# A one-core attention, MLP and expert-lookup kernel: one hand-written list of all products, a bank for each, seven banks until the first scores

## Chip, cores and metric

The kernel runs on one core of a Trainium2 chip. The metric is the device time of one execution in microseconds. Everything is float32; the large products run in float32r, each as three products of a high and a low half.

## What is computed

For 1024 tokens of 256 values: `xn` is the layer norm of x, and the result is x plus three branches of `xn`.

```python
# linear attention with decay, 16 heads of 16
q, k, v = xn @ Wq, xn @ Wk, xn @ Wv            # q, k get rope, then elu + 1
beta = clip(sigmoid(xn @ Wg + bg), 0.8, 0.9995)
S = S * beta_t + outer(k_t, v_t);  z = z * beta_t + k_t
y_t = (q_t @ S) / (q_t . z + eps)              # then y @ Wo + bo
# expert lookup: product keys, 512 experts
queries = (xn @ W_q).reshape(2, n, 64); routing = queries @ keys     # two sides, 64 keys each
top 8 of each side -> 64 pair sums -> top 8 pairs -> softmax weights
experts = sum over the 8 chosen e of silu(xn . down_embed[e]) * weight[e] * up_embed[e]
# dense MLP
mlp = silu(xn @ gate_w) * (xn @ up_w) @ down_w     # 256 -> 1024 -> 256
```

## The kernel before

It is written engine by engine, each engine with its own list of instructions in a fixed order, and counting semaphores between them. TensorE is PE, VectorE DVE, ScalarE ACT, GpSimd POOL, the engine that issues most transfers SP. An engine never passes over an instruction that waits.

The names of the work: `xT` transposes one group of 128 normalised tokens (eight of them, `transpose_xn`, L621); `qk` t is queries and keys of token tile t (`queries_keys`, six matmuls of 512 columns, L612); `v` t the values and gates of tile t (`v_and_z`, six of 272 columns); `queries` and `routing` the two sides of the lookup (`queries`, L612, and `routing`, L635); `h` the products with all 512 expert rows (four per half of the tokens); `gate` and `up` the MLP (eight each per half); `pT` the transposes of the expert weights of one group (L773); `fin` the products that make the output of a group: eight with `down_w` (L786), two with `Wo` (L797), four with the up-embedding (L800).

The attention goes in eight chunks of 128 tokens. Of each chunk PE does Z (`denominators`, L707 and L710), T (`head_transposes`, L721), S (`scores`, L738), U (`chunk_update`, L748) and Y (`outputs`, L759 and L764). DVE does `key_sums` (L1023), `query_weights` (L1029 to L1035), four masks of scores (L1043), `chunk_sum` (L1052) and `advance_state` (L1064). POOL does `query_dot`, `query_scale` and `key_scale`; ACT does `copy_heads` and `copy_y`.

On DVE there are also `rope` (two products a tile, L886), `feature` (L892), `mlp` (the product of silu and up, L1015), and the lookup: `best` (L933), `best_at` (L938), `best_pairs` (L943), `mark_pairs` (L948), `indices`, `count_pairs`, `match_x` (L965), `sums`, `rank_y` (four times, L990 and L993), and `prob_mask` (L1005), eight per group:

```python
for i in range(NXI):      # NXI = 8
    one = v.tensor_scalar(prob[:, g % GPH, i, :], yrank[:, g, :], xcount[:, g, i:i + 1], xw[:, g, i:i + 1], ALU.is_le, ALU.mult)
```

PE's order up to the loop is: four transposes, qk 0, two transposes, qk 1, two transposes, queries of both sides, v 0 and 1, routing of both sides, v 2 to 7, qk 2 and 3, the transpose of the decay factors (`beta_transpose`, L670). Then comes a generated list ORDER: per half four `h`, eight pairs of gate and up, then per group three steps `fin0`, `fin1`, `fin2`; a chunk starts at every sixth entry. The products of the list use banks 0 to 2 in turn, and each waits until the reader of the third last one is done. Scores own banks 3 to 6. Bank 7 holds both Z (columns 0 to 255) and U (the same columns), so Z of chunk c waits for `chunk_sum` of chunk c-1.

DVE runs moments and scales of the layer norm, the low halves of `xn` and of weights, and then follows ORDER too. ACT normalises all eight groups (L470), takes high halves and applies silu and exp. ACT loads a function table when a function of another set follows (ACT_TABLE_LOAD). POOL splits the early weights and two of the four MLP blocks, rotates for rope (L348), scales and multiplies the masks with `yw` (L412).

Of the kernel before, what the change touches and what calls it, by code (L numbers as in the profile page):

```python
# [5 lines left out]
F32 = mybir.dt.float32  # L6
# [41 lines left out]
FRONT = 4  # L48
START, PERIOD = 6, 6


def main_order():

    order = []
    for half in range(HALVES):
        order += [("h", half * EC + e) for e in range(EC)]
        for m in range(MC):
            order += [("gate", half * MC + m), ("up", half * MC + m)]
        if half == 0:
            order += [("qk", FRONT), ("qk", FRONT + 1)]  # L60
        for i in range(GPH):
            order += [("fin0", half * GPH + i), ("fin1", half * GPH + i), ("fin2", half * GPH + i)]
            if half == 0 and i < 2:
                order.append(("qk", FRONT + 2 + i))
    return order


def place_order(order):

    places = []  # L70
    for kind, i in order:
        if kind == "fin0":
            places += [("pT", i), ("fin", i)] if i % GPH == 0 else [("fin", i)]
        elif kind == "fin1":
            places += [("pT", i + 1)] if i % GPH < GPH - 1 else []
        elif kind != "fin2":
            places.append((kind, i))
    return places


ORDER = main_order()
PLACES = place_order(ORDER)
PLACE_OF = {what: n for n, what in enumerate(PLACES)}
# [13 lines left out]
def build(nc, x, w_qk, w_vr, w_gu, w_de, w_down, w_ue, w_o, bg, bo, consts, out):  # L97
# [4 lines left out]
    with ExitStack() as ctx:  # L102
# [22 lines left out]
        ROPES = 2  # L125
# [47 lines left out]
        de_sb = sil[:, :, :]  # L173
# [47 lines left out]
        def con(name):  # L221
# [7 lines left out]
            std_ready rstd_ready shift_ready xn_ready xnT_done xnT_hi xnT_lo qk_w_hi qk_w_lo vr_w_hi vr_w_lo gu_hi gu0_lo gu1_lo gu2_lo gu3_lo  # L229
            qr_done qrT_ready route_done route_ready z_ready zb_ready zexp_ready zden_ready zrec_ready beta_ready  # L230
            betaT_done decT_ready dec_done dec_ready rdec_ready endcol_ready enddec_done enddec_ready qk_done v_done v_ready
# [3 lines left out]
            beyond1_ready xw_ready prob0_ready prob2_ready prob_ready zc_done zt_ready qz_ready densum_ready den_ready  # L235
            qscale_ready qs_ready tr_done k_ready qp_ready qm_ready s_done sc_ready u_done upd_ready state_ready y_done yT_ready
            gate_done up_done silu_ready mlp_ready h_done h_ready pT_done coef_ready fin_done xb_ready fin_ready
# [9 lines left out]
        V_BANKS = (6, 7, 4)  # L247

        def steps(n):
            return [(c, n - START - PERIOD * c) for c in range(NT) if 0 <= n - START - PERIOD * c <= 8]  # L250

        def place(kind, i):
            return bank[PLACE_OF[kind, i] % 3]

        def wait_place_free(eng, kind, i):

            n = PLACE_OF[kind, i]
            if n < 2:
                eng.wait_ge(S["qrT_ready"], n + 1)
                return  # L260
            if n == 2:
                eng.wait_ge(S["route_ready"], 1)
                return
            was, j = PLACES[n - 3]
            if was == "gate":
                eng.wait_ge(S["silu_ready"], j + 1)
            elif was == "up":
                eng.wait_ge(S["mlp_ready"], j + 1)
            elif was == "h":
                eng.wait_ge(S["h_ready"], j + 1)  # L270
            elif was == "qk":
                eng.wait_ge(S["ropeAB_ready"], 2 * j + 2)
            elif was == "pT":
                eng.wait_ge(S["coef_ready"], j + 1)
            else:
                eng.wait_ge(S["fin_ready"], j + 1)
# [10 lines left out]
        def _(sp):  # L287
            def x_in(T):
                sp.dma_start(work[:, T * 2 * HID:(T + 1) * 2 * HID], x[:, T * 2 * HID:(T + 1) * 2 * HID]).then_inc(S[f"x{T}_in"], 16)

            def gate_up_in(w):
                sp.dma_start(stage(w), w_gu[:, w, :].rearrange("p (k n) -> p k n", k=KC)).then_inc(S[f"gu{w}_in"], 16)
# [7 lines left out]
            sp.dma_start(early[:, b:N_EARLY], w_vr).then_inc(S["vr_in"], 16)  # L300
            gate_up_in(0)
            gate_up_in(1)
            gate_up_in(2)
            gate_up_in(3)
            sp.dma_start(de_sb.rearrange("p k n -> p (k n)"), w_de).then_inc(S["de_in"], 16)
            sp.dma_start(headrows, consts[:, n_rope:n_const]).then_inc(S["headrows_in"], 16)
# [5 lines left out]
            for T in range(NG // 2):  # L312
                sp.wait_ge(S["u_done"], T + 1)
                sp.dma_start(phi[:, T, :], x[:, T * 2 * HID:(T + 1) * 2 * HID]).then_inc(S[f"x_again{T}"], 16)
# [6 lines left out]
        def _(pool):  # L321
            g = nc.gpsimd
            g.dma_start(ident, consts[:, 0:P]).then_inc(S["ident_in"], 16)
# [3 lines left out]
            g.memset(ones, 1.0).then_inc(S["ones_ready"], 1)  # L327
            g.memset(vpad[:, :, :, D:2 * D], 0.0).then_inc(S["v_zero"], 1)

            def weights_hi():  # L330
                pool.wait_ge(S["qk_in"], 16)
                at = slice(early_at(WQK), early_at(WVG))
                g.tensor_copy(early_p[:, HI, at], early[:, at]).then_inc(S["qk_w_hi"], 1)
# [4 lines left out]
            def weights_lo():  # L338
                pool.wait_ge(S["vr_w_hi"], 1)
                at = slice(early_at(WVG), early_at(KEYS))  # L340
                g.tensor_tensor(early_p[:, LO, at], early[:, at], early_p[:, HI, at].bitcast(F32), ALU.subtract).then_inc(S["vr_w_lo"], 1)
# [66 lines left out]
            def probabilities(q):  # L408
# [3 lines left out]
                g.tensor_tensor(prob[:, b], prob[:, b], yw[:, q].unsqueeze(1).broadcast_to([P, NXI, NKEY]), ALU.mult).then_inc(S["prob2_ready"], 1)  # L412
# [10 lines left out]
            weights_lo()  # L423
            rotate(0)
            split_weights(pool, g, 0)
            rotate(1)
            split_weights(pool, g, 2)
            weight_exponents()
            rotate(2)
            rotate(3)  # L430
            key_scale(0)
            pair_sums()
            key_scale(1)
            for n, (kind, i) in enumerate(ORDER):
                for c, step in steps(n):
# [4 lines left out]
                    if step == 3 and 2 <= c + 1 < NT:  # L440
                        key_scale(c + 1)
                if kind == "qk":
                    rotate(i)
                if n == 4:
                    weigh_pairs()
                if n == 7:
                    count_x()
                if n == 12:
                    scale_xw()
                if n in (18, 20, 22, 24):  # L450
                    probabilities((n - 18) // 2)
                if n in (38, 41, 44, 47):
                    probabilities(GPH + (n - 38) // 3)
                if n in (15, 21, 36, 46):
                    add_bias((15, 21, 36, 46).index(n))
# [4 lines left out]

# [777 lines left out]
```

## Time and profile before

| | us |
|---|---|
| median of 3 runs | 207.18 (206.96 to 208.73) |
| profiled execution | 208.51 |
| span of its trace, first to last instruction | 206.7 |
| PE busy in it | 181.2 |
| DVE, POOL, ACT busy | 136.1, 69.7, 62.8 |

The span is what the trace shows; the execution's time lies 1.8 us around it.

### The profile page before, as it was taken

The numbers are of one execution on the slowest core, as the hardware profiler recorded it, in microseconds if no ns is written. First come the engines' busy times: TensorE is split into PE (matmuls) and PEld (weight loads), VectorE is DVE, ScalarE is ACT, GpSimd is POOL, SyncE is SP. The second block draws the span as 40 slices with busy tenths as digits, with TensorE's granted clock in tenths as the row PEclk, the third lists the DMA queues.
The fourth block names the chain that finished last, engine by engine and source line by source line (L and its number), as shares of the span: only waits on it lengthen the run. The fifth ranks groups of instructions, "written<-read, shape, count | busy, mean of one in ns | idle before, by whom it ended". The sixth has DMA issues, their size and how long they took to land.

```text
span 206.7 us, 3165 instructions
## 1 busy us (share of the span) xinstructions
PE 181.2 (88%) x1144; PEld 146.3 (71%) x1144; DVE 136.1 (66%) x353; ACT 62.8 (30%) x135; POOL 69.7 (34%) x83
## 2 busy tenths in 40 slices
PE   0297995799779999985799999999999999999994
PEld 0155993578557777864688778878787787888993
DVE  1698679599997479999886851299788745321200
ACT  2458995373131131341022201325113133000000
POOL 7253939243630441567233224015227310000000
PEclk9999999579969999999579999999999999999999
DMA  5999300000001001001000110000000000000101
GB/s 128 329 419 411 115 6 0 0 0 0 0 0 44 10 2 56 0 0 51 3 0 0 57 48 2 36 18 0 0 3 0 0 0 3 0 0 3 51 2 51
DMA packets 3648, 9.54 MB, mean 46 GB/s; under 512 B 449, under 2 KB 721, under 8 KB 3505
## 3 DMA queue, kind: packets, MB, share of 16 engines
q1 hardware_dynamic: 3456, 8.93, 11.5%
q0 software_dynamic: 176, 0.41, 1.0%
q8 instruction: 9, 0.15, 0.3%
q14 instruction: 7, 0.05, 0.1%
HBM read 8.29 MB, written 1.05 MB: 45 GB/s over the span
## 4 chain that ended last, share of the span: by engine, by line
PE 64%; DVE 22%; POOL 4%; issue 4%; ACT 3%; DMA 2%; SPq 0%; DVEq 0%; POOLq 0%; ACTq 0%
PE bank L612 25%; PE bank L786 12%; PE bank L800 6%; DVE prob L1005 4%; PE bank L738 4%; PE bank L764 4%; PE bank L797 3%; DMA work<-x 2%; PE bank L707 2%; PE bank L748 2%; PE bank L721 2%; PE bank L710 2%; DVE tops L938 2%; PE bank L759 1%; DVE phi L892 1%
## 5 line engine op out<-in xcount | busy, mean ns | idle before, releaser
L786 PE MATMUL bank<-down,mid 128*128 128x256 f32 x128 | 29.4, 380 | 0.0
L612 PE MATMUL bank<-xnT,gate_p 128*128 128x512 f32 x96 | 26.8, 416 | 0.0
L786 PEld LDWEIGHTS bank<-down,mid 128*128 128x128 f32 x128 | 24.7, 196 | 2.5 <-issue 0.2
L612 PE MATMUL bank<-xnT,up_p 128*128 128x512 f32 x96 | 25.5, 401 | 0.0
L1005 DVE TENSOR_SCALAR prob<-yrank,xcount,xw 128x64 f32<-128x64 f32 x64 | 23.9, 444 | 0.0
L612 PE MATMUL bank<-early_p,xnT 128*128 128x512 f32 (+1 forms) x96 | 22.6, 389 | 0.3 <-ACT yrank L490 0.3
L1043 DVE TENSOR_TENSOR early<-bank,cst 128x512 f32<-128x512 f32 x32 | 20.4, 682 | 2.1 <-PE bank L738 2.1
L612 PEld LDWEIGHTS bank<-xnT,up_p 128*128 128x128 f32 x96 | 18.0, 188 | 3.9
L612 PEld LDWEIGHTS bank<-xnT,gate_p 128*128 128x128 f32 x96 | 17.8, 197 | 4.2 <-DVE mid L1015 0.5
L1015 DVE TENSOR_TENSOR mid<-sil,bank 128x512 f32<-128x512 f32 x16 | 10.9, 684 | 13.5 <-PE bank L612 11.0
L362 POOL TENSOR_TENSOR qz<-phi,zt 128x256 f32<-128x256 f32 x8 | 8.1, 1015 | 34.2 <-DVE zt L1023 34.2
L612 PEld LDWEIGHTS bank<-early_p,xnT 128*128 128x128 f32 x96 | 17.1, 212 | 3.2 <-ACT yrank L490 0.5
L512 ACT ACTIVATE sil<-bank 128x512 f32<-128x512 f32 x16 | 9.6, 598 | 28.7 <-PE bank L612 28.7
L348 POOL TENSOR_TENSOR ropeA<-ropeA,phi 128x256 f32<-128x256 f32 x16 | 12.6, 811 | 16.3 <-DVE phi L886 16.3
L1077 DVE TENSOR_TENSOR phi<-bank,phi 128x256 f32<-128x256 f32 x8 | 3.4, 423 | 20.9 <-PE bank L800 20.9
L800 PE MATMUL bank<-ue,coef 128*128 128x256 f32 x64 | 15.1, 379 | 0.0
L612 PE MATMUL bank<-xnT,deT 128*128 128x512 f32 x48 | 14.4, 453 | 0.0
L369 POOL TENSOR_TENSOR phi<-phi,qscale 128x256 f32<-128x256 f32 x8 | 6.7, 839 | 21.1 <-DVE qscale L1035 21.1
L1071 DVE TENSOR_TENSOR coef<-bank,work 128x512 f32<-128x512 f32 x8 | 5.5, 687 | 12.6 <-PE bank L773 12.6
L800 PEld LDWEIGHTS bank<-ue,coef 128*128 128x128 f32 x64 | 12.2, 190 | 1.6
L530 ACT ACTIVATE yT<-bank 128x256 f32<-128x256 f32 x8 | 3.1, 386 | 32.5 <-PE bank L764 32.5
L621 PE MATMUL bank<-cst,xn 128*128 128x128 f32 x16 | 4.5, 400 | 9.6 <-ACT xn L470 9.2
(132 smaller groups left out, 303.8 us busy)
## 6 DMA issues: line engine op xcount, KB each, us to landing
work<-x SPq DMA_DIRECT2D x4, 256.0 KB, 6.8
prob<-w_gu SPq DMA_DIRECT2D x2, 512.0 KB, 10.3
mid<-w_gu SPq DMA_DIRECT2D x2, 512.0 KB, 11.4
down<-w_down SPq DMA_DIRECT2D x1, 1024.0 KB, 14.1
phi<-x SPq DMA_DIRECT2D x4, 256.0 KB, 3.1
out<-phi SPq DMA_DIRECT2D x4, 256.0 KB, 2.0
early<-w_vr SPq DMA_DIRECT2D x1, 528.0 KB, 9.6
early<-w_qk SPq DMA_DIRECT2D x1, 512.0 KB, 6.8
```

The source lines that it names most:

```text
L348: g.tensor_tensor(a[:, :, s, :], a[:, :, s, :], b[:, :, 1 - s, :], ALU.add).then_inc(S["rot_ready"], 1)
L362: g.tensor_tensor(qz[:], phi[:, c, 0:HID], zt[:, c % 2], ALU.mult).then_inc(S["qz_ready"], 1)
L369: g.tensor_tensor(qq, qq, qscale[:, c % 2].unsqueeze(2).broadcast_to([P, HEADS, D]), ALU.mult).then_inc(S["qs_ready"], 1)
L512: a.activation(sil[:, u % 2], place("gate", u)[:], ACT.Silu).then_inc(S["silu_ready"], 1)
L612: mm = t_.matmul(out_, lhs(a), rhs(b), start=i == 0, stop=i == n - 1)
L738: mm = t_.matmul(bank[3 + tile][:, u * 2 * P:(u + 1) * 2 * P], k_plain(c)[at, u, :], q_masked(c)[at, u, :, :].rearrange("p o n -> p (o n)" ...
L764: mm = t_.matmul(bank[6][TILE * tile:TILE * tile + TILE, u * P:(u + 1) * P], vpad[:, c, 4 * u + tile, o * D:o * D + TILE], sc[:, tile // 2 ...
L786: t_.matmul(o, mid[:, m, group_cols(g, HT)], down[:, m, :], start=m == 0, stop=False)
L800: mm = t_.matmul(o, coef[:, g % 2, e, :], ue[:, e, :], start=False, stop=e == EC - 1)
L1005: one = v.tensor_scalar(prob[:, g % GPH, i, :], yrank[:, g, :], xcount[:, g, i:i + 1], xw[:, g, i:i + 1], ALU.is_le, ALU.mult)
L1015: v.tensor_tensor(mid[:, u % MC, :], sil[:, u % 2], place("up", u)[:], ALU.mult).then_inc(S["mlp_ready"], 1)
L1043: v.tensor_tensor(sc[:, half, b, :].rearrange("p (i n) -> p i n", n=P), bank[3 + tile][:].rearrange("p (i n) -> p i n", n=P), con("causal" ...
```

## The change

All products after the front stand in one text, ORDER_TEXT, each with a letter and a number (k qk, h, g gate, u up, r queries, t routing, p pT, d the eight products with `down_w`, o the other six of a group). A table gives each a bank: entries 0 to 13 take the oldest of banks 0 to 6, later ones the oldest of 0 to 2. The lists of the other engines hang on places of that text (AT), and the chunks start at given places: Z at Z_AT, T at T_AT, S and U two entries after T, Y four after, the state five after. Queries and routing move from ahead of the values into the text; qk 2 comes ahead of the values, values get four banks, qk 3 goes into the text. Z gets columns 256 to 511 of bank 7, U keeps 0 to 255, and each still waits for the reader of the one before it. The decay factors use bank 7 alone.

The eight mask instructions of a group become one of 128x512 without the factor `xw`; POOL multiplies by it in an instruction of its own. The output of a group is added in two steps on DVE (`add_down`, then `finish`), since d and o have a bank each. DVE normalises groups 0, 1, 3, 5 and 7, ACT 2, 4 and 6. The high half of the q and k weights goes from POOL to ACT, the low half of the value and routing weights from POOL to DVE. The q and k weights are loaded second, `ident` from ACT's queue, the expert rows (`w_de`) ahead of the MLP weights and into `yT` in place of `sil`; x and the MLP weights lie in blocks in memory. `ropeA` has three slots in place of two.

```diff
+FRONT = 3
+ORDER_TEXT = """h0 k3 r0 g0 r1 g1 t0 u0 u1 t1 h1 g2 g3 h2 h3 u2 g4 u3 k4 g5 u4 k5 u5 g6 u6 g7 u7 k6 d0 d1 d2 p0 o0 p1 k7 p2 o1
+o2 g8 p3 h4 d3 u8 u9 g9 h5 h6 h7 u10 g10 o3 u11 g11 g12 g13 g14 u12 u13 u14 g15 u15 p4 d4 o4 p5 p6 d5 d6 o5 o6 p7 d7 o7"""
+Z_AT = (11, 13, 22, 26, 33, 38, 45, 53)
+T_AT = (16, 20, 25, 29, 37, 42, 50, 56)
+MANY_BANKS = 14
+AT = dict(best0=5, best1=8, best_at0=10, best_at1=13, best_pairs=13, mark_pairs=15, indices=15, match_x=18, sums=20, rank_y=(18, 24, 25, 29), prob_mask=(30, 31, 32, 34, 39, 41, 46, 50), pair_sums=10, exponents=9, weigh=17, count_x=20, scale_xw=28, prob=(31, 32, 33, 37, 42, 45, 46, 52), bias=(19, 28, 39, 48), window=19, gate_decay=0, beta_T=4, scan=2, decay_T=6, dec=5, keep=2, scale0=5, scale1=5, gu2_hi=0, gu3_hi=2, gu2_lo=5, gu3_lo=4, feature3=7)
+LAG = dict(rope=0, mlp=4, feat=4)
...
+    for n, what in enumerate(w for w in ORDER):
+        allowed = (0, 1, 2) if n >= MANY_BANKS else (0, 1, 2, 3, 4, 5, 6)
+        b = min(allowed, key=lambda b: age[b])
...
             x_in(0)
+            sp.dma_start(early[:, a:b], w_qk).then_inc(S["qk_in"], 16)
             x_in(1)
-            sp.dma_start(early[:, a:b], w_qk).then_inc(S["qk_in"], 16)
...
+                pool.wait_ge(S["xw_ready"], 1)
+                g.tensor_tensor(prob[:, b], prob[:, b], xw[:, q].unsqueeze(2).broadcast_to([P, NXI, NKEY]), ALU.mult).then_inc(S["prob2_ready"], 1)
...
             root(0)
-            normalise(0)
-            normalise(1)
+            early_hi()
+            xnT_hi(0)
+            xnT_hi(1)
             root(1)
...
             copy_v(0)
+            features(0)
             copy_v(1)
-            features(0)
-            copy_route(0)
-            copy_route(1)
             copy_v(2)
             copy_v(3)
             copy_v(4)
             features(1)
-            weights_hi(3)
+            weights_hi(1)
             copy_v(5)
...
+            for t in range(FRONT):
+                transpose_xn(2 * t)
+                transpose_xn(2 * t + 1)
+                queries_keys(t)
+            for g in range(2 * FRONT, NT):
                 transpose_xn(g)
...
             moments(0)
             variances(0)
-            moments(1)
             scales(0)
-            variances(1)
-            scales(1)
-            early_lo()
+            normalise(0)
+            normalise(1)
             xnT_lo(0)
             xnT_lo(1)
+            early_lo()
+            moments(1)
+            variances(1)
             moments(2)
+            scales(1)
...
             scales(3)
+            normalise(7)
+            vr_lo()
             xnT_lo(4)
             xnT_lo(5)
-            rope(0)
             xnT_lo(6)
             xnT_lo(7)
+            rope(0)
             rope(1)
+            rope(2)
+            embed_lo()
+            feature(0)
             split_weights(dve, v, 1)
...
-                for i in range(NXI):
-                    one = v.tensor_scalar(prob[:, g % GPH, i, :], yrank[:, g, :], xcount[:, g, i:i + 1], xw[:, g, i:i + 1], ALU.is_le, ALU.mult)
-                one.then_inc(S["prob0_ready"], 1)
+                v.tensor_tensor(prob[:, g % GPH], yrank[:, g].unsqueeze(1).broadcast_to([P, NXI, NKEY]),
+                                xcount[:, g].unsqueeze(2).broadcast_to([P, NXI, NKEY]), ALU.is_le).then_inc(S["prob0_ready"], 1)
...
+            def add_down(g):
+                dve.wait_ge(S["d_done"], g + 1)
+                dve.wait_ge(S["xb_ready"], g // 2 + 1)
+                v.tensor_tensor(fin[:, g], place("down", g)[:, 0:HID], fin[:, g], ALU.add).then_inc(S["fa_ready"], 1)
```

## Rows read from the trace of the kernel before

**Rows 1.** The page: PE's share, then DVE and PE's granted clock in 40 slices.

```profile
PE 181.2 (88%) x1144; PEld 146.3 (71%) x1144; DVE 136.1 (66%) x353; ACT 62.8 (30%) x135; POOL 69.7 (34%) x83
...
DVE  1698679599997479999886851299788745321200
...
PEclk9999999579969999999579999999999999999999
```

**Rows 2.** Waits of PE: its line, whom it waited for, total us, times, longest.

```profile
PE bank L621 <- ACT xn L470: 9.2, 2, 8.1
PE bank L707 <- DVE upd L1052: 3.5, 1, 3.5
PE bank L721 <- POOL phi L369: 3.0, 1, 3.0
PE bank L670 <- DVE yrank L906: 2.3, 1, 2.3
```

**Rows 3.** Stretches: busy us of PE, PEld, DVE, ACT, POOL, then PE's granted clock.

```profile
42.40:73.20 30.80, 27.78 (x156) 21.77 (x155) 25.40 (x98) 8.72 (x17) 12.33 (x13) 0.92 0.03 9
95.00:99.00 4.00, 0.91 (x5) 0.45 (x3) 4.00 (x12) 0.00 (x0) 2.29 (x4) 0.95 0.10 37
99.00:105.40 6.40, 5.97 (x26) 4.82 (x30) 5.66 (x10) 0.00 (x0) 1.65 (x1) 0.50 0.01 3
106.10:203.80 97.70, 97.12 (x662) 80.46 (x658) 51.01 (x115) 19.87 (x43) 20.47 (x27) 1.00 0.03 12
160.10:167.60 7.50, 7.44 (x63) 5.92 (x64) 5.54 (x14) 0.98 (x2) 1.85 (x3) 1.00 0.00 0
```

**Rows 4.** Timeline of the first 25 us: start, us, engine, line, count.

```profile
8.09 1.09 PE L621 MATMUL bank<-cst,xn 128*128 128x128 f32 x4 [8.09 <-ACT xn L470]
8.48 1.04 POOL L333 CAST early_p<-early 128x1024 fp32r<-128x1024 f32 x1 [3.81 <-DMA early<-w_qk]
9.56 1.23 DVE L924 TENSOR_TENSOR early_p<-early,early_p 128x1024 fp32r<-128x1024 f32 x1
11.59 2.90 PE L612 MATMUL bank<-early_p,xnT 128*128 128x512 f32 x6
19.66 3.04 PE L612 MATMUL bank<-xnT,early_p 128*128 128x512 f32 x12 [1.49 <-DVE xnT L874]
```

**Rows 5.** Groups by line and shape: count, busy us, mean ns of one.

```profile
L1005 DVE TENSOR_SCALAR prob<-yrank,xcount,xw 128x64 f32<-128x64 f32 x64 | 23.9, 444 | 0.0
L965 DVE TENSOR_TENSOR xmatch<-xi,cst 128x512 bf16<-128x512 f32 x1 | 0.7, 689 | 0.0
L412 POOL TENSOR_TENSOR prob<-prob,yw 128x512 f32<-128x512 f32 x8 | 10.6, 1328 | 4.7 <-DVE prob L1005 4.7
L993 DVE TENSOR_REDUCE yrank<-ymatch 128x128 f32<-128x1024 bf16 x4 | 4.9, 1220 | 0.1
L933 DVE MAX8 tops<-route 128x8 f32<-128x64 f32 x16 | 2.1, 202 | 0.0
L886 DVE TENSOR_TENSOR phi<-bank,recur 128x512 f32<-128x512 f32 x8 | 5.4, 679 | 0.0
L1077 DVE TENSOR_TENSOR phi<-bank,phi 128x256 f32<-128x256 f32 x8 | 3.4, 423 | 20.9 <-PE bank L800 20.9
```

**Rows 6.** Timeline of DVE, two groups of masks: start, us, line, shape, count.

```profile
73.25 1.88 DVE L1005 TENSOR_SCALAR prob<-yrank,xcount,xw 128x64 f32<-128x64 f32 x8
...
85.63 4.06 DVE L1005 TENSOR_SCALAR prob<-yrank,xcount,xw 128x64 f32<-128x64 f32 x8
```

**Rows 7.** Chain that ended last, four pieces: start, us, product, matmuls.

```profile
181.74 0.44 PE bank L773 x4
182.18 0.87 PE bank L797 x4
183.05 1.73 PE bank L800 x8
184.77 3.45 PE bank L786 x16
```

More of the change, by code:

```diff
@@ L46 @@
 PASSES = ((HI, HI), (HI, LO), (LO, HI))
[L48 to L65, printed above, removed]
@@ new lines, with early_places, bank_table @@
+LAG = dict(rope=0, mlp=4, feat=4)
+def early_places():
+    out = []
+    for t in range(FRONT):
+        out += [(("xT", 2 * t), 2 * t % 3), (("xT", 2 * t + 1), (2 * t + 1) % 3), (("qk", t), 3 + t)]
+    for g in range(2 * FRONT, NT):
+        out.append((("xT", g), g % 3))
+    for t in range(NT):
+        out.append((("v", t), (6, 7, 4, 5)[t % 4]))
+    return out
+def bank_table():
+    used, bank_of, was = {}, {}, {}
+    for what, b in early_places():
+        bank_of[what], was[what], used[b] = b, used.get(b), what
+    age = {b: n for n, b in enumerate((0, 1, 2, 3, 6, 7, 4, 5))}
+    for n, what in enumerate(w for w in ORDER):
+        allowed = (0, 1, 2) if n >= MANY_BANKS else (0, 1, 2, 3, 4, 5, 6)
+        b = min(allowed, key=lambda b: age[b])
+        age[b] = 100 + n
+        bank_of[what], was[what], used[b] = b, used.get(b), what
+        if n < MANY_BANKS:
+            last = dict(used)
+    return bank_of, was, last
@@ L85 @@
+BANK_OF, WAS_IN, LAST_EARLY = bank_table()
+BANK7 = [what for n in range(len(ORDER)) for what in [("Z", c) for c in range(NT) if Z_AT[c] == n] + [("U", c) for c in range(NT - 1) if T_AT[c] + 2 == n]]
 CONST_PARTS = [("ident", P), ("xno", NXI * TOPK), ("chunkcol", NT), ("parity", 2), ("key32", NKEY), ("rank1", TOPK), ("causal", P),
@@ L255, in wait_place_free, with wait_read @@
[L255 to L259, printed above, removed]
-                return
[L261 to L265, printed above, removed]
+            return bank[BANK_OF[kind, i]]
+        def wait_read(eng, what):
+            if what is None:
+                return
+            kind, j = what
+            if kind == "xT":
+                eng.wait_ge(S["xnT_lo"], j + 1)
+            elif kind == "v":
+                eng.wait_ge(S["z_ready"], j + 1)
+            elif kind == "queries":
+                eng.wait_ge(S["qrT_ready"], j + 1)
+            elif kind == "routing":
+                eng.wait_ge(S["route_ready"], j + 1)
+            elif kind == "gate":
@@ L593, in _ @@
                     expert_silu(i)
-                for c, step in steps(n):
-                    if step == 3:
+                if kind == "queries":
+                    copy_queries(i)
+                if kind == "routing":
+                    copy_route(i)
+                if n == AT["gu2_hi"]:
+                    weights_hi(2)
+                if n == AT["gu3_hi"]:
+                    weights_hi(3)
+                if n == AT["dec"]:
+                    act.wait_ge(S["dec_done"], 1)
+                    a.activation(dec[:].rearrange("p t h -> p (t h)"), bank[7][:, P:2 * P], ACT.Copy).then_inc(S["dec_ready"], 1)
+                for c, step in t_steps(n):
+                    if step == 0:
                         copy_heads(c)
-                    if step == 7:
+                    if step == 4:
                         copy_y(c)
-                if n >= 1 and ORDER[n - 1][0] == "qk":
-                    features(ORDER[n - 1][1])
         @block.tensor
@@ L626, in queries @@
                 pe.wait_ge(S["xnT_lo"], NG)
-                product(bank[half][:], [(lambda s, k=k: early_w(WQR, s)[:, k, :], lambda s, k=k: xnT[:, s, k, half * 512:half * 512 + 512])
+                wait_place_free(pe, "queries", half)
+                product(place("queries", half)[:], [(lambda s, k=k: early_w(WQR, s)[:, k, :], lambda s, k=k: xnT[:, s, k, half * 512:half * 512 + 512])
                                         for k in range(KC)]).then_inc(S["qr_done"], 1)
@@ L880, in rope @@
                     dve.wait_ge(S["rope_in"], 16)
-                o = bank[3 + t % 3] if t < FRONT else place("qk", t)
+                o = place("qk", t)
                 if t >= ROPES:
@@ L1107, in _ @@
             feature(1)
[L1108 to L1111 removed]
             feature(2)
[L1113 to L1116 removed]
             for n, (kind, i) in enumerate(ORDER):
[L1118 removed]
+                if n == AT["gate_decay"]:
+                    gate_bias()
+                    gate_decay()
+                if n == AT["feature3"]:
+                    feature(3)
@@ L1134, in _ @@
+                if n == AT["sums"]:
                     sums()
-                if n in (17, 19, 21, 23):
-                    prob_mask((n - 17) // 2)
-                if n in (37, 40, 43, 46):
-                    prob_mask(GPH + (n - 37) // 3)
-                for c, step in steps(n):
-                    if step == 8 and c < NT - 1:
+                if n in AT["prob_mask"]:
+                    prob_mask(AT["prob_mask"].index(n))
+                for c, step in t_steps(n):
+                    if step == 5 and c < NT - 1:
```

431 lines of the change are left out of this document (209 added, 222 removed).

## Prediction

> **What bounds the kernel now.** I read the page first, then the waits of PE, then its stretches. PE is busy for 181.2 of 206.7 us, DVE for 136.1 [rows 1]: PE sets the time, and a gain must come from the 25.5 us in which it is idle or from its slow clock. The slices show where. The clock is full from the twenty-second slice on and falls in three places ahead of it, and DVE stands at 9 around each [rows 1]. The waits say the same: 9.2 us for the first normalised tokens, and then 2.3 us for the decay factors, 3.0 for the first scaled queries and 3.5 for a chunk update, single waits on DVE or on POOL behind DVE [rows 2]. From 95 to 99 us PE works 0.91 us while DVE works all four; after it the granted clock is 0.50, the lower of its two levels (1.2 GHz), until 105.4 [rows 3]. From 106.1 to its last product at 203.8 PE is busy for 97.1 of 97.7 us at full clock, with DVE at 51.0 [rows 3]. So the last hundred us can give almost nothing: what the change is worth is how much earlier the state that PE has at 106.1 is reached. That state is my yardstick: the start of the second half of `fin` of group 0.
>
> **The front, part by part.** The scales of groups 0 and 1 no longer queue behind x's second block, so the first transposes come at about 6.3 us, where they came at 8.09 [rows 4]. That buys little, for qk 0 needs the low half of its weights. Those weights were there at 8.48 [rows 4]; loaded one block earlier I put them at 7.3 (bounds 6.3 and 8.5). ACT's high half takes the place of POOL's 1.04, two high halves of `xn` follow it at 0.4, then DVE's two low halves and its 1.23 for the weights: qk 0 starts at 10.8, before at 11.59, and takes 2.9 us, as before, at half rate [rows 4]. But moments of x's second block now stand behind that 1.23 on DVE. They end at 11.5, their scales at 13.0, the next transposes come at 13.7, the low halves of groups 2 and 3 behind two more blocks of moments at 16.2. qk 1 runs until 18.4, groups 4 and 5 are transposed, and DVE does `normalise(7)` (it waits for group 5) and the low half of 800 weight columns (1.23 x 800/1024 = 0.96) ahead of low halves 4 and 5. qk 2 runs from 21.2 to 22.6, the last low half is there at 24.2, and the values start. Before, the long run of products started at 19.66 [rows 4], with one qk less done (1.5 us). The front is thus about 3.0 us **later**, bounds 1.0 and 4.0.
>
> From there PE has few waits, but the decay factors keep the others back. `rope(0)` has moved behind the last low half, ACT's second copy of values behind the features of tile 0, and the gate bias behind `feature(2)`. I follow these lists: last value product done at 32.5, decay factors' input at 40.0, transposes of them at 43.8 (they stand behind t0, which waits for ACT's copy of r0), ACT's copy at 44.9 behind `silu(1)`. DVE's `keep_decay` starts there; before, at 42.4. DVE waits idle some 3 us for it.
>
> **The stretch that DVE fills.** From `keep_decay` to the first mask of expert weights (`prob_mask(0)`, now at entry 30) DVE has one list. Before, 42.4 to 73.2 held part of the same work, up to the first mask: 25.4 us busy [rows 3]. Ahead of that mask the list now holds in addition: the sixteen `best` 2.1, two more `rank_y` of two instructions at 1.2, 4.8 [rows 5]; a low half of MLP weights 1.2 [rows 4]; ropes 4 to 6, two products of 0.68 each, overlapping a little, 3.9; features 3, 4 and 5 and `mlp` 6 and 7 at 0.68, 3.4; two `add_down` at 0.42, 0.8 [rows 5]. Chunks: in 160.1 to 167.6 DVE does one whole chunk and one `mlp`, 5.5 us [rows 3], so a chunk is 4.9. The list gains one and three quarters of a chunk and the key sum of another, 9.2. Sum: 25.4 + 2.1 + 4.8 + 1.2 + 3.9 + 3.4 + 0.8 + 9.2 = 50.8. With 1.4 us of waits (pair sums and `count_x` on POOL) the first mask starts at 44.9 + 50.8 + 1.4 = 97.1.
>
> PE's own products in this stretch need some 46 us, and seven banks let it run ahead only while entries are below 14. From u2 on each product waits for a bank of three, and the bank for `mlp` or `rope` on DVE: k4 waits for `mlp(2)` about 1.7 us, the first scores wait for ACT, which stood behind `silu(4)`, and T of chunk 2 waits for DVE's query weights. These waits cost nothing by themselves: PE meets DVE again at p0.
>
> **Masks.** Eight instructions of 444 ns a group, 23.9 in all, become one of 128x512; the nearest row with two SBUF inputs is 0.69 [rows 5], so 5.5 in all. DVE is spared 18 us, but those masks now stand behind DVE's filled stretch, where four groups stood within it. POOL pays 1.33 more a group [rows 5], 10.6 in all, from 70 to 80 us, off the path except at p0: there mask, two products and the small addition are in a row, 0.7 + 2 x 1.33 + 0.2 = 3.6. p0 starts at 100.7.
>
> Two groups of masks took 1.88 and 4.06 us [rows 6], the second with POOL's products between them. The Trainium skill (SBUF — State Buffer, section "SBUF: two separate sides") has it that DVE, when it reads two SBUF inputs, and GpSimd exclude each other for a whole instruction. By that rule, as an estimate, the new mask waits up to one POOL product, p0 and the end come up to 1.3 us later, and the growth in POOL's work speaks against the change; without it the sum stands. It is the slower rival below.
>
> **The sum.** At p0 PE has done, beyond the yardstick, d1 and d2 (3.45) and a T (0.44), and lacks p0 and p1 (0.88) and o0 (0.87 + 1.73) [rows 7]: 0.4 ahead. From the yardstick PE needed 97.7 us [rows 3], so it ends at 100.7 + 97.3 = 198.0, and the span at 200.9, with the 2.9 between the last product and the end of the span (last addition and store, unchanged). That is 5.8 less than 206.7. The profiled execution took 208.51, 1.8 over its span, and lies 1.3 above the median; 200.9 + 1.8 - 1.3 = 201.4. Other edits: the split output adds 8 x 0.42 on DVE, 0.8 counted above, the rest where DVE has 47 us free of 98 [rows 3]; if that cover were gone, 2.5. `normalise` on DVE costs 0.42 a group (bounds 0.2 and 0.6) and is in the walk. Separate columns of bank 7 take no wait away by themselves, since each still waits for the other's reader; early Z gets the key sums out sooner, worth nothing while DVE is full. Costing them below nothing has no place, for DVE's list is as long with them.
>
> **Rivals.** *PE bounds throughout.* If DVE's stretch is shorter than summed, or starts sooner, PE runs at its floor: 181.2 less 7 for products at half clock (3.0 of it in 99 to 105.4 [rows 3]), less 11 done in the front, from 24.2, plus 2.9, 190; anything between that and 197.5 belongs here. For it: DVE is spared 18 us in all. Against: the sum of 50.8 is made of measured means, and only `keep_decay` some 4 us earlier gets there. *The low clock comes back.* PE has 8 us of waits spread over the stretch and one of 2.5 at p0 itself, and a wait of 2.3 was followed by the fall in slice eight [rows 1, 2]. A fall costs 3.0 [rows 3]. One at p0 is paid in full, since PE is the bound from there: 204.4; with a further one late in the stretch 207. *Slower.* DVE's stretch grows under POOL: about 30 of its 50.8 us read SBUF alone, and the masks show 4.06 against 1.88 [rows 6]. 8 us more in the stretch put the end at 209.4, past the limit of no change; it decides when that part grows by 27%, and 50% gives 216. For it: POOL's rotations, pair sums, exponents and its MLP split fall into the stretch. Against: the 25.4 taken from before hold such contention already. That seven banks do not let PE run ahead in fact is no rival but part of the forecast.
>
> **Chances and range.** Forecast (197.5 to 204) 0.50; PE bounds (188 to 197.5) 0.16; low clock (204 to 209) 0.21; slower (over 209) 0.13. The measurement tells 1% from no change, 2.1 us: faster means below 205.1, slower above 209.3. Faster is 0.50 + 0.16 + 0.07 of the third case, 0.73; the rest of it is no change, 0.14; slower 0.13. The range leaves a tenth on each side: 194, into the second case, to 208.5, into the third; it also takes the front's bounds, 1.0 later to 2.0 earlier, and the mask's 1.3.
>
> **What would show it.** The values start near 24 us, later than 19.66; DVE stands at 9 from 45 to 97; p0 near 100.7 after a wait of 2 to 3 us on POOL; waits on `mlp` and `rope` by products from u2 to u7; then PE full to within 3 us of the end. I am wrong if PE has p0 done by 95, if DVE has gaps in the stretch, or if the front runs no later than before.

## The result, and the profile after

The changed kernel takes 191.41 us (median of 4 runs, 190.90 to 191.50), the kernel before on the same chip 207.95 (median of 4, 206.96 to 209.07). The ratio is 0.9198, 95% interval 0.9138 to 0.9258: faster by 8%. Forecast were 201.4 us and a range from 194 to 208.5; the direction was right, the size too small by 10.0 us, and the time lies below the range. What came true is the first rival, "PE bounds throughout", whose floor was worked out as 190 us of span; the profiled execution has a span of 189.6 and took 191.38. The profile of the kernel before is of one of its slower executions (208.51 against a median of 207.95), so some 0.6 of the 17.1 us of span compared below are not the change's.

The page of the changed kernel, its parts 1 and 2: share of each engine, then DVE and PE's granted clock in 40 slices, to be laid beside [rows 1].

```profile
PE 173.3 (91%) x1144; PEld 142.0 (75%) x1144; DVE 122.4 (65%) x310; ACT 70.8 (37%) x139; POOL 72.9 (38%) x88
...
DVE  2798948499999999969497549455418246231130
PEclk9999999999999999999999999999999999999999
```

PE issues the same 1144 instructions in 7.9 us less (181.2 to 173.3). That fits the three falls of the clock that are gone: the mean granted clock before, 0.959 over 206.7 us, leaves some 8.5 us to lose (an estimate). PE is idle for 16.3 us of the span, before for 25.5. These two, 7.9 and 9.2, are the 17.1 us of span that were gained. DVE lost 13.7 us of work and 43 instructions.

The waits of PE in the changed kernel (its line, whom it waited for, total us, times, longest), beside [rows 2].

```profile
PE bank L653 <- DVE xn L1107: 6.1, 1, 6.1
PE bank L645 <- DVE early_p L939: 2.1, 1, 2.1
PE bank L785 <- DVE early L1061: 1.4, 1, 1.4
PE bank L645 <- DVE xnT L890: 1.0, 1, 1.0
```

The first is the start of the kernel, the second the weights of qk 0, the fourth the values. Of the waits on decay factors, scaled queries and chunk update, 2.3, 3.0 and 3.5 us before, the one for scaled queries is 0.3 and the other two no longer stand among PE's waits; behind the front one wait of 1.4 stands, for the masked scores of chunk 0.

Stretches of the changed kernel, beside [rows 3]: busy us and instructions of PE, PEld, DVE, ACT and POOL, then PE's granted clock, DMA share and GB/s. The first goes from `keep_decay` to the first mask of expert weights, the second to p0, the third to the last product.

```profile
37.10:88.50 51.40, 48.92 (x333) 39.24 (x335) 49.05 (x153) 25.80 (x42) 23.70 (x30) 1.00 0.06 17
88.50:93.00 4.50, 4.50 (x44) 3.95 (x37) 2.33 (x4) 3.60 (x8) 2.64 (x3) 1.00 0.00 0
93.00:186.70 93.70, 93.25 (x643) 76.95 (x641) 46.06 (x92) 17.44 (x37) 31.01 (x36) 1.00 0.03 12
```

In the first stretch both lists are full: DVE 49.05 and PE 48.92 of 51.40. From there on PE has no gap that matters, and the last 2.9 us of the span are as before.

The timeline of the changed kernel's front, beside [rows 4]: start, us, engine, line, operation, count, and what the engine waited for.

```profile
5.10 1.06 ACT L494 ACTIVATE early_p<-early 128x1024 fp32r<-128x1024 f32 x1
...
9.23 2.93 PE L645 MATMUL bank<-early_p,xnT 128*128 128x512 f32 x6 [2.08 <-DVE early_p L939]
...
12.69 2.30 PE L645 MATMUL bank<-early_p,xnT 128*128 128x512 f32 x6
13.58 0.75 DVE L890 TENSOR_TENSOR xnT<-bank,xnT 128x256 fp32r<-128x256 f32 x2
15.18 1.64 PE L645 MATMUL bank<-early_p,xnT 128*128 128x512 f32 x6
...
18.79 1.75 PE L645 MATMUL bank<-early_p,xnT 128*128 128x272 f32 x12 [1.04 <-DVE xnT L890]
...
24.17 0.39 ACT L520 ACTIVATE vpad<-bank 128x256 f32<-128x256 f32 x1
24.50 0.41 ACT L520 ACTIVATE vpad<-bank 128x256 f32<-128x256 f32 x1
...
37.06 0.95 DVE L933 RECIPROCAL rdec<-dec 128x128 f32<-128x128 f32 x1 [2.17 <-ACT dec L628]
```

The values start at 18.79 (forecast 24.2; before, the long run of products started at 19.66, with one qk less done) and `keep_decay` at 37.06 (forecast 44.9, before 42.4). qk 1, the second group of six, starts ahead of the low halves of groups 2 and 3 at 13.58: it reads the columns of group 1 alone, and its wait asks for two groups.

The timeline of the changed kernel around the first mask and p0.

```profile
76.75 0.60 DVE L1082 SCALAR_TENSOR_TENSOR state<-state,enddec,upd 128x128 f32<-128x128 f32 x2
...
80.59 7.08 PE L803 MATMUL bank<-down,mid 128*128 128x256 f32 x32
...
88.51 0.68 DVE L1023 TENSOR_TENSOR prob<-yrank,xcount 128x512 f32<-128x512 f32 x1
...
89.20 1.63 DVE L1082 SCALAR_TENSOR_TENSOR state<-state,enddec,upd 128x128 f32<-128x128 f32 x2
89.28 1.40 POOL L431 TENSOR_TENSOR prob<-prob,yw 128x512 f32<-128x512 f32 x1 [3.72 <-DVE prob L1023]
...
93.02 0.60 PE L794 MATMUL bank<-cst,prob 128*128 128x128 f32 x4
```

p0 starts at 93.02 with no wait ahead of it; forecast were 100.7 and a wait of 2 to 3 us for POOL. Ahead of the mask the d of two groups (d0 and d1) takes PE 7.08, thirty-two matmuls; d2 follows at 89.55. POOL's last step for p0 ends at 92.07, so PE comes to p0 0.95 after it is ready.

### The profile page after: what moved, and what is told of

Same layout as the page of the kernel before. It is cut to its first block, busy times and chain, and to the rows that moved or that the text cites. A ratio compares the mean times of both kernels' runs of the same rounds, so it can differ in the third digit from the quotient of the medians.

```text
span 189.6 us, 3161 instructions
## 1 busy us (share of the span) xinstructions
PE 173.3 (91%) x1144; PEld 142.0 (75%) x1144; DVE 122.4 (65%) x310; ACT 70.8 (37%) x139; POOL 72.9 (38%) x88
## 4 chain that ended last, share of the span: by engine, by line
PE 68%; DVE 12%; issue 7%; POOL 5%; ACT 4%; DMA 2%; POOLq 0%; DVEq 0%; ACTq 0%
PE bank L645 26%; PE bank L803 15%; PE bank L817 7%; PE bank L814 4%; PE bank L758 3%; PE bank L785 3%; POOL ropeA L367 2%; PE bank L769 2%; PE bank L794 2%; DVE tops L958 2%; DMA work<-x 2%; PE bank L741 2%; PE bank L780 2%; PE bank L653 1%; PE bank L728 1%
## 5 line engine op out<-in xcount | busy, mean ns | idle before, releaser
L803 PE MATMUL bank<-down,mid 128*128 128x256 f32 x128 | 28.6, 379 | 0.0
L645 PE MATMUL bank<-xnT,gate_p 128*128 128x512 f32 x96 | 25.7, 403 | 0.0
L645 PE MATMUL bank<-xnT,up_p 128*128 128x512 f32 x96 | 25.0, 399 | 0.0
L645 PEld LDWEIGHTS bank<-early_p,xnT 128*128 128x128 f32 x96 | 16.1, 203 | 8.0 <-DVE early_p L939 2.5
L381 POOL TENSOR_TENSOR qz<-phi,zt 128x256 f32<-128x256 f32 x8 | 7.0, 874 | 18.1 <-DVE zt L1041 18.0
L431 POOL TENSOR_TENSOR prob<-prob,yw 128x512 f32<-128x512 f32 x8 | 10.8, 1346 | 7.5 <-DVE prob L1023 7.5
L645 PE MATMUL bank<-xnT,deT 128*128 128x512 f32 x48 | 13.1, 408 | 0.0
L1095 DVE TENSOR_TENSOR phi<-bank,phi 128x256 f32<-128x256 f32 x8 | 3.4, 422 | 15.0 <-PE bank L803 15.0
L388 POOL TENSOR_TENSOR phi<-phi,qscale 128x256 f32<-128x256 f32 x8 | 5.0, 622 | 17.0 <-DVE qscale L1053 17.0
L1100 DVE TENSOR_TENSOR phi<-bank,phi 128x256 f32<-128x256 f32 x8 | 3.4, 424 | 11.8 <-PE bank L817 11.7
L645 PEld LDWEIGHTS bank<-xnT,deT 128*128 128x128 f32 x48 | 8.7, 188 | 1.8 <-issue 0.2
```

The source lines that it names most:

```text
L381: g.tensor_tensor(qz[:], phi[:, c, 0:HID], zt[:, c % 2], ALU.mult).then_inc(S["qz_ready"], 1)
L645: mm = t_.matmul(out_, lhs(a), rhs(b), start=i == 0, stop=i == n - 1)
L803: mm = t_.matmul(place("down", g)[:, 0:HID], mid[:, m, group_cols(g, HT)], down[:, m, :], start=m == 0, stop=m == MC - 1)
```

## The experiments

All are one edit of the changed kernel, but for two of the kernel before. The kernel before had medians of 206.91, 206.65 and 207.22 us on the three chips used, and every ratio is against it. The changed kernel was timed apart from these; its 191.41 is what losses are taken from. one_slot and w_qk_third, which take as long, had 191.25 and 191.28 on two of the three chips. "Theory 1" and the rival are told anew for each in the expectations.

**masks_eight.** Eight masks a group, by the weight of x, in place of one mask and POOL's second product; all else of the change stays.

```diff
...
-   v.tensor_tensor(prob[:, g % GPH], yrank[:, g] ..., xcount[:, g] ..., ALU.is_le)
+   for i in range(NXI):
+       v.tensor_scalar(prob[:, g % GPH, i, :], yrank[:, g, :], xcount[:, g, i:i + 1], xw[:, g, i:i + 1], ALU.is_le, ALU.mult)
```

> The changed kernel with the masks of before: eight small instructions a group with the factor xw on DVE, one product less on POOL. Theory 1 (the gain is that PE is hardly ever kept waiting; the masks now stand behind the stretch that DVE fills, where DVE has half its time free): 191.4 to 193.5 us, only the mask ahead of the first transposes of weights is paid, 1 to 3 us longer. Rival (DVE being spared 18 us is itself the gain): most of the 16 us is given back, 200 us or more.

Measured 196.97, ratio 0.9515 (0.9439 to 0.9592): 5.6 us lost, between the two expectations. `keep_decay` to the first mask takes 51.46 as in the changed kernel, so DVE's eight masks cost nothing there (`keep_decay` itself starts at 37.90, 0.8 later than in the changed kernel, in a part that the edit leaves alone). They cost behind p0: PE's waits, timeline and granted clock of this kernel.

```profile
PE bank L777 <- DVE early L1060: 3.6, 2, 1.8
...
99.32 1.64 DVE L1022 TENSOR_SCALAR prob<-yrank,xcount,xw 128x64 f32<-128x64 f32 x7
...
100.88 0.41 DVE L1099 TENSOR_TENSOR phi<-bank,phi 128x256 f32<-128x256 f32 x1
...
101.21 1.27 DVE L1060 TENSOR_TENSOR early<-bank,cst 128x512 f32<-128x512 f32 x2
...
102.54 0.71 PE L777 MATMUL bank<-ring,state 128*128 128x128 f32 x4 [1.72 <-DVE early L1060]
...
122.99 0.71 PE L777 MATMUL bank<-ring,state 128*128 128x128 f32 x4 [1.84 <-DVE early L1060]
...
PEclk9999999999999999999999999699999999999999
```

The masks stand ahead of the masked scores in DVE's list, and PE's state product (L777) waits for these, 1.72 us and 1.84. Behind the second, the clock falls in one slice (6 of 10). "DVE is half free behind p0" is true of the sum and not of this place in the list.

**three_banks.** Three banks for all products from the start.

```diff
-MANY_BANKS = 14
+MANY_BANKS = 0
...
+    last = dict(used)
```

> The changed kernel with banks 0 to 2 alone for the whole list; its order stays. Theory 1: the first fourteen products then wait for readers that run 1 to 2 us behind them, which delays the decay factors by as much; 193 to 196 us. Rival (seven banks, by letting PE run ahead until the first scores, are the gain): 199 us or more, with waits of PE of over 2 us between 27 and 47 us and the clock falling after one. If banks mean nothing: 191.4 within 0.5.

Measured 196.66, ratio 0.9524 (0.9461 to 0.9588), 5.2 us lost; just above theory 1's range, under the rival's. The waits of PE that the changed kernel doesn't have (the third was 1.4):

```profile
PE bank L646 <- ACT work L569: 1.6, 1, 1.6
PE bank L646 <- DVE mid L1034: 1.1, 1, 1.1
...
PE bank L786 <- DVE early L1062: 2.1, 1, 2.1
```

`keep_decay` comes at 38.72 and the first mask 53.2 later, at 91.88. Seven banks are thus worth some 1.7 us ahead of `keep_decay` and 1.7 within the stretch in the profiled execution, which at 194.75 was the fastest. The other four, 196.61 to 197.03, have a mean granted clock of 0.991 where this one has 1.00; over 194.9 us of span that stands for some 1.8 us (an estimate), but where their clock fell no profile shows.

**before_one_mask.** The kernel before, with the one mask a group and POOL's second product and nothing else of the change.

> The kernel before with one part of the change alone: one mask instruction a group, the factor xw on POOL. Theory 1: in the kernel before the masks of the first four groups stand within DVE's full stretch; without 12 us of them the waits of 0.8 and 3.5 us at 90 to 99 us and the fall of the clock behind them (3.0 us) go, 200 to 202 us, the two earlier falls stay. Rival (masks alone are the gain): 195 us or less. If POOL's second product takes the place of DVE's masks: 206 to 209 us.

Measured 206.82 beside 206.91, ratio 0.9988 (0.9933 to 1.0043): nothing at all, though DVE's mask rows fall from 23.9 to 6.2 us and its total from 136.1 to 121.1. Timeline of this kernel, then PE's granted clock.

```profile
89.55 1.11 DVE L895 SCALAR_TENSOR_TENSOR phi<-ropeA,phi 128x512 f32<-128x512 f32 x1 [2.71 <-ACT ropeA L507]
...
93.65 1.79 DVE L895 SCALAR_TENSOR_TENSOR phi<-ropeA,phi 128x512 f32<-128x512 f32 x1 [1.79 <-ACT ropeA L507]
...
97.90 0.95 PE L710 MATMUL bank<-phi,cst 128*128 128x256 f32 x2 [3.28 <-DVE upd L1053]
...
PEclk9999999699999999999699999999999999999999
```

The freed time turns into two waits of DVE, 2.71 and 1.79, for ACT's exponential, which waits for POOL's rotation. POOL starts the second of these rotations at 90.06, 3.2 us after DVE's rope for it, behind its two products for a mask (1.27 and 1.04). The second product, the price of the one mask, is thus part of that wait, and by its time the third expectation, 206 to 209, came true. The chunk update still comes late behind them, PE still waits 3.28 for it (3.5 in [rows 2]), and the clock falls again.

**before_one_mask_lag.** The same, with DVE's feature four entries behind its qk, where it was two.

```diff
-   if n >= 2 and ORDER[n - 2][0] == "qk":
-       feature(ORDER[n - 2][1])
+   if n >= 4 and ORDER[n - 4][0] == "qk":
+       feature(ORDER[n - 4][1])
```

> The kernel before with one mask a group and DVE's feature two entries later (four behind its qk, as the changed list has it). Theory 1 (with fewer masks DVE only waited, 2.7 and 1.8 us, for ACT's exp of features 4 and 5, which come behind POOL's rotation and a table load, and the chunk update stood behind that wait): the wait of 3.3 us for the chunk update and the clock's fall behind it go, 199 to 203 us, where masks alone gave nothing. Rival (POOL's masks or the score masks are the cause): 205 to 208 us.

Measured 205.20 beside 207.22, ratio 0.9899 (0.9809 to 0.9988). The wait for the chunk update falls from 3.3 to 0.3, as expected, but the time falls by 2.0 us, 1%, where 4 to 8 were expected: the waits for scaled queries grow from 3.3 to 5.8, the one below among them, 6 us behind the place of the other, and the clock drops again in its slice (7 of 10). The wait was moved to the next link.

```profile
103.79 1.12 PE L724 MATMUL bank<-cst,phi 128*128 128x128 f32 x4 [2.50 <-POOL phi L369]
```

**lookup_first.** The changed list, with queries and routing put ahead of the first gates.

```diff
-h0 k3 r0 g0 r1 g1 t0 u0 u1 t1 h1
+r0 r1 h0 t0 k3 t1 g0 g1 u0 u1 h1
```

> The changed kernel with queries and routing at the head of the list: r0 r1 h0 t0 k3 t1 g0 g1 u0 u1, in place of h0 k3 r0 g0 r1 g1 t0 u0 u1 t1; all else stays. Theory 1: the first products fill PE while the decay factors are made, whichever they are, but rope of k3 now stands behind the wait for the decay factors on DVE; 191 to 194 us. Rival (the lookup behind the first gates is a main part of the gain): 196 us or more.

Measured 195.60, ratio 0.9462 (0.9415 to 0.9510), 4.2 us lost, more than theory 1 expected and less than the rival. `keep_decay` comes at 37.09, where it was, but the stretch to the first mask takes 55.8. Waits of PE that the changed kernel lacks, then DVE in the timeline:

```profile
PE bank L728 <- DVE zt L1041: 1.3, 1, 1.3
PE bank L728 <- POOL phi L374: 1.3, 1, 1.3
PE bank L645 <- DVE mid L1033: 1.0, 1, 1.0
...
44.53 0.83 DVE L908 SCALAR_TENSOR_TENSOR phi<-ropeA,phi 128x512 f32<-128x512 f32 x1 [3.11 <-ACT ropeA L536]
```

DVE does the rope of k3 at 39.11, behind `keep_decay`, where the changed kernel does it at 32.09, and then waits 3.11 for POOL's rotation and ACT's exponential of it. So the loss is that of queries and routing moved ahead together with k3's rope moved behind the decay factors; the two were not tried apart.

**one_slot.** Key sums and chunk updates in the same columns of bank 7 again.

```diff
-zb = bank[7][:, HID:2 * HID]
+zb = bank[7][:, 0:HID]
```

> The changed kernel with key sums and chunk updates in the same columns of bank 7; the waits between them stay as they are, each for the reader of the one before. Theory 1: separate columns take no wait away, 191.4 within 0.4. Rival (the two slots let PE write one while DVE reads the other): 192.5 to 195 us, with waits of the key-sum product for the chunk update.

Measured 191.25, ratio 0.9262 (0.9198 to 0.9326): nothing, as forecast.

**qk_waits_more.** In the changed kernel the product qk t waits for low halves of groups 0 to 2(t//2)+1. Here it waits for groups 0 to 2t+1, which is what the prediction took the line to say.

```diff
-pe.wait_ge(S["xnT_lo"], 2 * (t // 2) + 2)
+pe.wait_ge(S["xnT_lo"], min(2 * t + 2, NG))
```

> The changed kernel with the wait that the prediction assumed: qk t waits for the low halves of groups 0 to 2t+1, so qk 1 for four groups and qk 2 for six, where the text waits for two and four. Theory 1 (this misreading is the larger part of the front's error): the values start 3 to 5 us later than at 18.8, and the end moves as far, 194 to 197 us. Rival (the front has slack; the later lists decide): 191.4 to 192.5 us.

Measured 195.79, ratio 0.9476 (0.9417 to 0.9536): 4.4 us lost, as expected. PE in the timeline of this kernel:

```profile
14.46 2.93 PE L645 MATMUL bank<-early_p,xnT 128*128 128x512 f32 x6 [1.36 <-DVE xnT L890]
...
20.39 1.66 PE L645 MATMUL bank<-early_p,xnT 128*128 128x512 f32 x6 [2.15 <-DVE xnT L890]
...
23.64 1.61 PE L645 MATMUL bank<-early_p,xnT 128*128 128x272 f32 x11 [1.15 <-DVE xnT L890]
```

The values start at 23.64 (forecast 24.2), `keep_decay` at 41.91, and the first mask at 93.37, again 51.46 later. In this profiled execution (196.20, granted clock 1.00) the early loss passes through to the end unchanged: 4.85 us at the values, 4.8 in the span. The other three, 195.25 to 196.77, have a mean granted clock of 0.982, and no profile shows where it fell.

**w_qk_third.** The weights of qk loaded behind x's second block, as before.

> The changed kernel with the transfers' order of before at one place: the q and k weights behind x's second block. Theory 1: the weights land some 1 to 2 us later, ACT's high half and the high halves of xn behind it too, and the start of qk 0 and the end with them: 192 to 193.5 us. Rival (the weights' place in the queue is hidden): 191.4 within 0.4.

Measured 191.28, ratio 0.9263 (0.9216 to 0.9310): no effect. The rival was right, and the earlier load is worth nothing.

**warm.** Seven products of 256 columns from a tile of ones into bank 7, five before the first transposes and two behind the first four, add work that nothing reads.

> The changed kernel with products of no use into bank 7: five of 256 columns from 1.9 us on, while PE has nothing, and two between the first transposes and qk 0. Theory: qk 0 and qk 1 take 2.9 and 2.3 us at the lower level of the clock; at the upper one they take 1.4 each. But groups 2 and 3 come from ACT and DVE at 11.9 and the last low half at 18.5, so only what PE itself delays is won: 189.5 to 191 us. Rival (the front's chain lies on DVE and ACT throughout): 191.4 within 0.4. If the products of no use stand in the way: 192 or more.

Measured 190.71 (190.63 to 191.16), ratio 0.9237 (0.9189 to 0.9284), span 188.9, with the values at 18.11 and `keep_decay` at 36.35. On the same chip w_qk_third, which takes as long as the changed kernel, had 191.03 to 191.63. It is the fastest version here, by some 0.6 us, as its theory expected; the ratios' intervals overlap. qk 0 in its timeline:

```profile
8.84 1.66 PE L645 MATMUL bank<-early_p,xnT 128*128 128x512 f32 x6 [1.29 <-DVE early_p L947]
```

The last three ask what bounds the stretch of 51.4 us. They ran on one chip, where `keep_decay` starts at 37.46 to 37.53.

**dve_more.** Two reductions over 1024 elements that nothing reads, 2.34 us on DVE, behind `match_x`.

> The changed kernel with two reductions of 1024 elements more on DVE at the place of match_x, 2.4 us in the middle of the stretch; they read constants and nobody waits for them. Theory 1 (DVE's list bounds the stretch; PE has 2.5 us free in it): the first mask, p0 and the end come 2.0 to 2.6 us later, 193.4 to 194.0 us. Rival (PE bounds the stretch, its 48.9 busy us of 51.4; DVE only fills up behind it): 191.4 to 192.0 us.

Measured 195.88, ratio 0.9424 (0.9319 to 0.9529): 4.5 us for 2.34, above both expectations. Timeline of this kernel, then its granted clock.

```profile
54.83 2.34 DVE L1175 TENSOR_REDUCE spare<-cst 128x8 f32<-128x1024 f32 x2
...
62.38 1.28 DVE L1062 TENSOR_TENSOR early<-bank,cst 128x512 f32<-128x512 f32 x2
...
63.72 1.94 PE L786 MATMUL bank<-early,vpad 128*32 128x128 f32 x32 [3.62 <-DVE early L1062]
...
PEclk9999999999999589999999999999999999999999
```

PE's wait for the masked scores of chunk 0 grows from 1.4 to 3.62, nearly the whole 2.34, and the clock falls in the two slices behind it, to 5 and 8 of 10.

**rank_later.** Three of the four places at which DVE does its ranks of y moved back, two of them past the first mask's entry.

```diff
-rank_y=(18, 24, 25, 29)
+rank_y=(18, 29, 36, 43)
```

> The changed kernel with rank_y 1, 2 and 3 at entries 29, 36 and 43 in place of 24, 25 and 29: 4.8 us of DVE's list leave the stretch for places where DVE has half its time free. Theory 1: DVE lets go and PE's own 2.5 us of waits in the stretch are what can be won, 189.0 to 190.5 us. Rival (PE bounds): 191.4 within 0.4. If the ranks stand in the way of the score masks behind p0: 192 or more.

Measured 192.08, ratio 0.9253 (0.9172 to 0.9334): nothing won, against theory 1. By its time the third expectation (192 or more) is just met, but not for its reason: PE's wait for masked scores behind p0 is 0.2 as in the changed kernel, and 0.5 of the 0.7 us lies ahead of `keep_decay`, which starts at 37.53.

**pe_more_early.** The product u5 done twice, the first time for nothing: six matmuls more on PE.

> The changed kernel with the product u5 done twice in its bank, 1.4 us more of PE in the same stretch. Theory 1: DVE bounds there, so less than half of it is paid, 191.4 to 192.1 us. Rival (PE bounds): all of it, 192.6 to 193.0 us.

Measured 192.94, ratio 0.9286 (0.9206 to 0.9367). The stretch in both, columns as above, rank_later first:

```profile
37.50:89.00 51.50, 48.79 (x337) 39.43 (x339) 44.54 (x150) 25.87 (x42) 22.79 (x30) 1.00 0.06 17
```

```profile
37.50:90.10 52.60, 50.23 (x340) 40.30 (x342) 49.11 (x154) 25.86 (x42) 23.37 (x30) 1.00 0.06 16
```

With 4.5 us of DVE's work gone (49.05 to 44.54) the stretch is as long as it was; with 1.3 us more of PE's (48.92 to 50.23) it grows by 1.1 (51.4 to 52.6, `keep_decay` at 37.52 and mask at 90.10). PE's list sets its length, and its few waits with it; theory 1, that DVE does, falls but for the one place that dve_more shows.

## Why the prediction was wrong

The sum of the prediction had four pieces; beside each what the changed kernel did.

| piece | forecast us | measured us | off |
|---|---|---|---|
| start to `keep_decay` | 44.9 | 37.06 | -7.8 |
| `keep_decay` to first mask | 52.2 | 51.45 | -0.8 |
| first mask to p0 | 3.6 | 4.51 | +0.9 |
| p0 to the last product's end | 97.3 | 93.7 | -3.6 |

With the 2.9 of the end this is 11.3 us of span, 200.9 against 189.6. The step from span to time was off by 1.3 the other way: 0.5 was added and 1.8 would have been right, which leaves the 10.0.

**"The front is thus about 3.0 us later": the step that failed.** It put qk 1 behind 16.2, for the low halves of groups 2 and 3. The wait's expression, `2 * (t // 2) + 2`, asks for two groups at qk 1 and four at qk 2; six were taken for qk 2. Making the kernel wait as the prediction read it puts the values at 23.64 and loses 4.4 us, so of the 5.4 us by which the values came early that one misreading is the greater part. The rest, some 0.6, goes with the weights of qk: taken as there at 7.3 with 6.3 as the lower bound, while ACT reads them at 5.10. qk 0 started at 9.23 where 10.8 was forecast. That this load was moved is not why: in w_qk_third it lands 4.1 us after its issue, 3.9 in the changed kernel and 6.8 before; what made it shorter was not tried. A further 2.4 us lie between values and `keep_decay`. The values themselves take 8.1 us, as forecast (8.3); from the last of them to `keep_decay` it is 10.2 where 12.4 was forecast. In that time a pair of ACT's copies, values and gates, comes every 0.33 us; whether this or another link of the chain is what was priced too high stays open.

**"p0, 0.4 ahead": a term mis-sized.** d1 and d2, two groups, were counted as 3.45. [rows 7] has the row that says otherwise: sixteen matmuls, 3.45 us, are one group's, and the changed kernel's row at 80.59 has 7.08 for two. So PE was 3.85 us ahead of the yardstick at p0 and needed 93.85 instead of 97.3; measured 93.7. The +0.9 in the row above is PE's too: mask, two products and small addition took 3.56, as forecast, but PE was still at d2 and came to p0 0.95 later.

**"The stretch that DVE fills": right in length, wrong in cause.** The 50.8 for DVE was 49.05, a good sum. But PE's own products were given as "some 46 us", and they are 48.92, as much as DVE's. The prediction doesn't show what it added up; with a d too little by 3.45 there as well it would be 49.4. Hence "PE meets DVE again at p0", and the wait of 2 to 3 us there, did not happen. rank_later and pe_more_early show PE as the bound. DVE isn't free for that: at one place, the masked scores of chunk 0, PE waits 1.4 for it, and dve_more shows that work put ahead of that place is paid in full and more.

**Right.** DVE at 9 through most of the stretch, PE full behind p0 (93.25 of 93.70), 2.9 at the end, the mask's price of 0.68, and no gain from separate columns. Two of its signs of being wrong came: p0 done by 95 (at 93.6), and a front that is earlier than before. The first rival named its own condition, `keep_decay` some 4 us earlier; it came 7.8 earlier, and the clock never fell, so the second and third rival had no place. That its floor of 190 lies within 1 us of the 189.6 is in part luck: PE's long run starts 5.4 us ahead of the 24.2 that it was counted from, and then takes 167.9 us where 163.2 were counted, 164.0 of them busy and 3.9 in waits. POOL's total, forecast to rise from 70 to 80 us, is 72.9.

**Where the gain comes from.** All of it lies ahead of p0: the kernel before was at the yardstick at 106.1, the changed one is at p0 at 93.0 with 3.85 us more done, which makes 17.0 of the 17.1 us of span. In the kernel before each of the three falls of the clock came right behind one of PE's waits for decay factors, scaled queries and chunk update; its timeline at these three places:

```profile
36.22 0.30 PE L670 MATMUL bank<-cst,yrank 128*128 128x128 f32 x1 [2.35 <-DVE yrank L906]
...
58.34 1.12 PE L721 MATMUL bank<-cst,phi 128*128 128x128 f32 x4 [3.02 <-POOL phi L369]
...
99.43 1.19 PE L707 MATMUL bank<-phi,cst 128*128 128x256 f32 x2 [3.52 <-DVE upd L1052]
```

In the changed kernel 0.3 us of these waits is left, and there is no fall. How long one wait is doesn't tell whether the clock falls behind it: it fell behind 1.84 in masks_eight, and not behind 2.1 in three_banks or behind 3.27 at 57.50 in before_one_mask_lag. For three parts it is shown what undoing each costs, through waits that come back: one mask 5.6, seven banks 5.2, the place of queries and routing (with k3's rope) 4.2. Of these only the masks were tried alone, and in the kernel before they are worth nothing. The shares don't add up, since each of these edits brings back a wait, and some of them also the clock. What the rest of the list's order, the front's new split among the engines and the blocks in memory are worth was not tried apart and stays unmeasured.

**The shared-pair rule.** In the rows above the first mask took 0.68 and p0 was not held. But one mask of eight was issued under a POOL product, and two state steps, 0.60 together at 76.75, took 1.63 when POOL's product ran beside them at 89.28. The timeline of the changed kernel around that mask:

```profile
116.93 1.27 POOL L431 TENSOR_TENSOR prob<-prob,yw 128x512 f32<-128x512 f32 x1
117.48 1.27 DVE L1023 TENSOR_TENSOR prob<-yrank,xcount 128x512 f32<-128x512 f32 x1
```

It ended 0.55 after the product. That agrees with the Trainium skill (SBUF — State Buffer, section "SBUF: two separate sides"), by which the two engines exclude each other for a whole instruction. What it costs here is 0.6 on one mask and 1.0 on two state steps, both off the path, as PE waits for DVE no longer than 0.2 behind p0, and the slower rival built on it was far off.

## What to carry to other kernels

When an order is walked, evaluate each wait's expression for each index, and count a product's instructions in a row before giving it a price: two such slips made 8 of the 11 us of error. Where two engines both look full, sum both lists with the same care, since the one counted loosely was the bound. And judge a saving on a busy engine by the place in its list that another engine waits for: 17.7 us less of masks were worth nothing in one order, and 12.1 less were worth 5.6 in another.

## What was not expected of the hardware

That qk 0 runs at half rate was forecast; that no clock row shows it was not. It takes 2.93 us for six matmuls of 512 columns at 9.23, and the same six take 1.64 at 15.18, while the granted clock reads 1.00 from 0 to 10 us and from 10 to 16.8 us alike. With idle products ahead of it (warm) qk 0 takes 1.66. So in this front PE's first products take nearly twice as long without the granted clock of these rows telling it, and work put ahead of qk 0 takes that away. The expectation of warm put it down to the lower level of the clock; no row here shows that level at this place, so the cause stays open.
